# Quantised cross-attention: three score slots, one bank for turned weights, straight-line pairs, and 32-bit copies by ScalarE

## What was changed

The scores get three slots (banks 0 to 5), taken in turn, and so do the maxima and biases. The weights are turned through one bank, 6, and mixed in bank 7; half of bank 7 takes the turned q and k of the next pair, in halves, at four units of the pair. All copies out of the bank of turned weights, and of q and k, are made by ScalarE, as 32-bit words: pairs of bf16 values are copied as one float32. On VectorE the maximum of unit n+2 now comes ahead of the rounding of unit n. ScalarE copies the weights of unit n-1 behind the exponential of n+1. No loop is left: all 128 units are written out.

```diff
+    ALL = PAIRS * UNITS
+    RING, TURNED, MIXED = 3, 6, 7
...
-        top, bias = ([sb(f"{n}{i}", [128, 1]) for i in range(2)] for n in ("top", "bias"))
+        top, bias = ([sb(f"{n}{i}", [128, 1]) for i in range(RING)] for n in ("top", "bias"))
...
+        half_made, half_kept = sem("half_made"), sem("half_kept")
...
-        TURN_Q, TURN_K = 4, 6
-        ON_VECTOR = (1, 4, 7, 10, 13)
...
+        TURNS = (2, 4, 10, 12)
+        def words(t):
+            return t.bitcast(F32)
+        def who(n):
+            return n // UNITS, n % UNITS // B, n % B
+        def score_banks(n):
+            return psum[:, 2 * (n % RING) * BANK:(2 * (n % RING) + 2) * BANK]
+        def row_of(n):
+            hp, p, j = who(n)
+            return hp * 2 + p + j * HEADS
+        def half_turned():
+            return core.bank_bf(MIXED)[:, BANK:2 * BANK]
+        def halves_before(n):
+            hp, u = divmod(n, UNITS)
+            if hp >= PAIRS - 1:
+                return len(TURNS) * (PAIRS - 1)
+            return len(TURNS) * hp + sum(t < u for t in TURNS)
...
-                def shift(hp, u):
-                    p, j = u // B, u % B
-                    pool.wait_ge(top_ready, UNITS * hp + (u + 1))
-                    at = hp * 2 + p + j * HEADS
-                    nc.gpsimd.tensor_scalar(bias[u % 2][:], top[u % 2][:], q_neg[:, at:at + 1], LN255,
+                def shift(n):
+                    pool.wait_ge(top_ready, n + 1)
+                    if n >= RING:
+                        pool.wait_ge(exp_done, n - RING + 1)
+                    at = row_of(n)
+                    nc.gpsimd.tensor_scalar(bias[n % RING][:], top[n % RING][:], q_neg[:, at:at + 1], LN255,
                                             ALU.mult, ALU.add).then_inc(bias_ready, 1)
-                for hp in range(PAIRS):
-                    for u in range(UNITS):
-                        shift(hp, u)
+                for n in range(ALL):
+                    shift(n)
...
-                def turn_k(hp):
-                    pe.wait_ge(qt_kept, hp + 1)
-                    turn(k_part, core.bank_bf(7), hp, kt_made)
+                def turn_half(src, hp, half):
+                    for i in range(PER_BANK):
+                        mm = nc.tensor.transpose(half_turned()[:, i * S:(i + 1) * S],
+                                                 src[:, half * PER_BANK + i].rearrange("p h w -> p (h w)")[:, hp * 2 * HW:(hp + 1) * 2 * HW],
+                                                 core.ident_bf[:])
+                    mm.then_inc(half_made, 1)
...
-                def scores(hp, s, u, first=False):
-                    p, j = u // B, u % B
-                    if u == 0:
-                        pe.wait_ge(kt_kept, hp + 1)
-                    if not first:
-                        pe.wait_ge(exp_done, UNITS * hp + u - 1)
+                def scores(n):
+                    hp, p, j = who(n)
+                    if n == 0:
+                        pe.wait_ge(kt_kept, 1)
+                    elif n % UNITS == 0:
+                        pe.wait_ge(half_kept, len(TURNS) * hp)
+                    if n >= RING:
+                        pe.wait_ge(exp_done, n - RING + 1)
                     for half in range(HALVES):
-                        mm = nc.tensor.matmul(bank[2 * (u % 2) + half], q_t[s][:, j * S:(j + 1) * S],
-                                              k_own[s][p][:, half * BANK:(half + 1) * BANK],
+                        mm = nc.tensor.matmul(bank[2 * (n % RING) + half], q_t[hp % 2][:, j * S:(j + 1) * S],
+                                              k_own[hp % 2][p][:, half * BANK:(half + 1) * BANK],
                                               start=True, stop=True)
                     mm.then_inc(s_made, 1)
-                def turn_probs(hp, u, first=False):
-                    pe.wait_ge(round_ready, UNITS * hp + (u + 1))
-                    if u > 1:
-                        wait_kept(pe, hp, u - 2)
-                    elif not first:
-                        wait_kept(pe, hp - 1, UNITS + u - 2)
+                def turn_probs(n):
+                    pe.wait_ge(round_ready, n + 1)
+                    if n > 0:
+                        pe.wait_ge(t_kept, n)
                     for m in range(B):
-                        mm = nc.tensor.transpose(core.bank_bf(4 + u % 2)[:, m * 128:(m + 1) * 128],
-                                                 e_big[u % 2][:, m * 128:(m + 1) * 128], core.ident_bf[:])
+                        mm = nc.tensor.transpose(core.bank_bf(TURNED)[:, m * 128:(m + 1) * 128],
+                                                 e_big[n % 2][:, m * 128:(m + 1) * 128], core.ident_bf[:])
                     mm.then_inc(t_made, 1)
-                def mix(hp, u, first=False, more=True):
-                    p, j = u // B, u % B
-                    wait_kept(pe, hp, u)
-                    if j == 0 and p == 0 and not first:
-                        pe.wait_ge(pv_kept, 2 * hp - 1)
-                    if j == 0 and p == 1:
-                        pe.wait_ge(kt_kept, hp + 2 if more else hp + 1)
-                        if not more:
-                            pe.wait_ge(pv_kept, 2 * hp)
+                def mix(n):
+                    hp, p, j = who(n)
+                    pe.wait_ge(t_kept, n + 1)
+                    if j == 0 and n > 0:
+                        pe.wait_ge(pv_kept, 2 * hp + p)
+                    if halves_before(n + 1) > 0:
+                        pe.wait_ge(half_kept, halves_before(n + 1))
                     for m in range(B):
-                        mm = nc.tensor.matmul(bank[6 + p][:, j * D:(j + 1) * D], e_t[u % 2][:, m, :],
-                                              v_int[:, m, bass.ds(hp * 2 * D + p * D, D)], start=(m == 0), stop=(m == B - 1))
+                        mm = nc.tensor.matmul(bank[MIXED][:, p * B * D + j * D:p * B * D + (j + 1) * D], e_t[n % 2][:, m, :],
+                                              v_int[:, m, hp * 2 * D + p * D:hp * 2 * D + (p + 1) * D],
+                                              start=(m == 0), stop=(m == B - 1))
                     if j == B - 1:
                         mm.then_inc(pv_made, 1)
-                def pair(hp, s, first, more):
-                    for u in range(UNITS):
-                        if more and u == TURN_Q:
-                            pe.wait_ge(kt_kept, hp + 1)
-                            if not first:
-                                pe.wait_ge(pv_kept, 2 * hp)
-                            turn(q_int, core.bank_bf(7), hp + 1, qt_made)
-                        if more and u == TURN_K:
-                            turn_k(hp + 1)
-                        if u + 2 < UNITS:
-                            scores(hp, s, u + 2)
-                        elif more:
-                            scores(hp + 1, 1 - s, u + 2 - UNITS)
-                        turn_probs(hp, u, first and u < 2)
-                        if u > 0:
-                            mix(hp, u - 1, first, more)
-                        elif not first:
-                            mix(hp - 1, UNITS - 1)
+                def unit(n):
+                    hp, u = divmod(n, UNITS)
+                    if n + RING < ALL:
+                        scores(n + RING)
+                    turn_probs(n)
+                    if n > 0:
+                        mix(n - 1)
+                    if hp + 1 < PAIRS and u in TURNS:
+                        at = TURNS.index(u)
+                        turn_half(q_int if at < 2 else k_part, hp + 1, at % 2)
...
-                scores(0, 0, 0, True)
+                scores(0)
                 pe.wait_ge(q_read, 4)
-                scores(0, 0, 1, True)
+                for n in range(1, RING):
+                    scores(n)
                 turn_first(1, qt_made)
                 pe.wait_ge(qt_kept, 1)
-                pairs_of(pe, pair)
-                mix(PAIRS - 1, UNITS - 1)
+                for n in range(ALL):
+                    unit(n)
+                mix(ALL - 1)
...
-                def keep_q(hp, s):
-                    act.wait_ge(qt_made, hp + 1)
-                    nc.scalar.copy(q_t[s][:], core.bank_bf(7)).then_inc(qt_kept, 1)
-                def keep_k(hp, s):
-                    act.wait_ge(kt_made, hp + 1)
-                    nc.scalar.copy(k_own[s][0][0:HW], core.bank_bf(7)[0:HW])
-                    nc.scalar.copy(k_own[s][1][HW:2 * HW], core.bank_bf(7)[HW:2 * HW]).then_inc(kt_kept, 1)
-                def exps(hp, u):
-                    p, j = u // B, u % B
-                    act.wait_ge(bias_ready, UNITS * hp + (u + 1))
-                    nc.scalar.activation(e[u % 2][:], psum[:, 2 * (u % 2) * BANK:(2 * (u % 2) + 2) * BANK], ACT.Exp,
-                                         bias=bias[u % 2][:],
-                                         scale=q_scale[:, bass.ds(hp * 2 + (p + j * HEADS), 1)],
```

(115 more changed lines are left out.)

## The program it belongs to

```python
q = (x @ Wq + bq).reshape(1, B * N, H, hd)
kv = (cond @ Wkv + bkv).reshape(1, -1, 2, H, hd)
k, v = (kv[:, :, 0], kv[:, :, 1])
q = jnp.transpose(q * scale, (0, 2, 1, 3))      # k and v likewise
q = _fq_sym(q, axis=-1)                          # x -> clip(round(x / s), -127, 127) * s
k = _fq_sym(k, axis=-1)
v = _fq_sym(v, axis=2)
attn = jnp.einsum('bhqd,bhkd->bhqk', q, k)
attn = jax.nn.softmax(attn.astype(jnp.float32), axis=-1)
attn = _fq_unsigned(attn, axis=-1)               # s = max / 255, round(x / s) * s
out = jnp.einsum('bhqk,bhkd->bhqd', attn, v)
out = jnp.transpose(out, (0, 2, 1, 3)).reshape(B, N, C)
return out @ Wp + bp
```

## Where the time went without the edit

| what | value |
|---|---|
| time, median of 3 | 1801.89 us (1801.33 to 1802.82) |
| profiled execution, its own time | 1814.06 us |
| span of its profile | 1812.3 us |
| busy over the span | TensorE 1459.7, VectorE 1102.7, ScalarE 835.3, GpSimd 513.1 us |
| busy in 1550 to 1600 us (clock 0.92) | TensorE 33.45, VectorE 44.31, ScalarE 43.65 us |
| busy in 1600 to 1650 us (clock 0.83) | TensorE 35.23, VectorE 44.02, ScalarE 44.04 us |
| copies of q and k for a next pair, each | ScalarE 1.01 us for q, twice 1.01 us for k |
| copy of mixed values, twice a pair | VectorE 0.280 us |
| eight turns of one unit | TensorE 0.62 us at the upper clock |

### One profiled run, no edit

One profiled execution on the slowest core, in us unless ns is written; L12 is line 12 of the kernel. 1 busy time (PEld: TensorE's weight loads), 2 busy tenths in 40 slices (PEclk: granted clock), 3 DMA queues, 4 the chain that ended last, 5 costly groups with the idle time before them and its releaser, 6 DMA issues. The chain is left out here.

```text
span 1812.3 us, 28768 instructions
## 1 busy us (share of the span) xinstructions
PE 1459.7 (81%) x10767; PEld 992.3 (55%) x10823; DVE 1102.7 (61%) x1838; ACT 835.3 (46%) x1703; POOL 513.1 (28%) x720
## 2 busy tenths in 40 slices
PE   6739999999986578979998869999997567676535
PEld 4427777778874233344444657777776344444323
DVE  4778888986425557546523233334335888888866
ACT  3336555664433245531101014434443788988734
POOL 1699999998801610000000000000001111111100
PEclk9869999998778679979999989999998898988867
DMA  3221333213110440033231420001000000000000
GB/s 91 76 50 27 77 83 82 56 34 85 31 36 15 59 64 11 2 113 102 82 101 50 145 81 25 30 23 35 23 26 18 1 2 1 0 0 0 1 0 24
DMA packets 88873, 79.80 MB, mean 44 GB/s; under 512 B 57311, under 2 KB 71775, under 8 KB 88559
## 3 DMA queue, kind: packets, MB, share of 16 engines
q1 hardware_dynamic: 88271, 78.07, 16.7%
q10 hardware_dynamic: 504, 0.41, 0.2%
HBM read 64.43 MB, written 7.47 MB: 40 GB/s over the span
## 5 line engine op out<-in xcount | busy, mean ns | idle before, releaser
L426 POOL TENSOR_TENSOR a_x_blocks<-a_x_blocks,a_xt_blocks 64x31 f32<-64x31 f32 (+15 forms) x248 | 198.1, 799 | 19.4
L421 POOL TENSOR_TENSOR a_xt_blocks<-a_l_blocks,a_x_blocks 64x31 f32<-64x31 f32 (+15 forms) x248 | 176.3, 711 | 64.0 <-DMA a_l_blocks<-delta_blocks 44.1
L2182 PE MATMUL psum<-c_xw,c_w_qkv 128*128 128x512 f32 x384 | 165.3, 593 | 0.0
L2830 ACT ACTIVATE e_e<-psum,e_bias,e_q_scale 128x1024 f32<-128x1024 f32 x128 | 154.6, 1208 | 22.6 <-POOL e_bias L2681 21.3
L2934 DVE TENSOR_REDUCE e_top<-psum 128x1 f32<-128x1024 f32 x128 | 156.2, 1221 | 10.0 <-PE psum L2716 8.7
L2672 POOL MEMSET e_k_own<- 64x1024 bf16 x4 | 3.8, 945 | 554.7 <-POOLq L62 554.5
L2716 PE MATMUL psum<-e_k_own,e_q_t 128*128 128x512 bf16 x215 | 79.1, 439 | 64.2 <-ACT e_e L2830 60.4
L2681 POOL TENSOR_SCALAR e_bias<-e_top,e_q_neg 128x1 f32<-128x1 f32 x128 | 53.2, 415 | 261.7 <-DVE e_top L2934 261.7
L2182 PEld LDWEIGHTS psum<-c_xw,c_w_qkv 128*128 128x128 f32 x384 | 72.8, 190 | 91.2 <-issue 90.9
L2728 PEld LDWEIGHTS psum<-ident_bf,e_e_big 128*128 128x128 bf16 x1024 | 66.6, 106 | 102.3 <-DVE e_e_big L2939 99.7
L2412 PE MATMUL psum<-x_chan,d_w_qkv 128*128 128x512 f32 x256 | 116.3, 598 | 0.0
(11 more groups left out here) (431 smaller groups left out, 3202.6 us busy)
## 6 DMA issues: line engine op xcount, KB each, us to landing
a_alpha<-delta_alpha SPq DMA_DIRECT2D x16, 512.0 KB, 5.2
c_mix<-expert_weights SPq DMA_DIRECT2D x16, 512.0 KB, 4.1
c_aw<-expert_weights SPq DMA_DIRECT2D x16, 512.0 KB, 3.9
c_w_qkv<-in_expert_qkv SPq DMA_DIRECT2D x16, 384.0 KB, 4.6
d_w_qkv<-in_heads_qkvo SPq DMA_DIRECT2D x16, 384.0 KB, 3.2
b_stack<-b_parts SPq DMA_DIRECT2D x90, 64.0 KB
a_w_qk<-in_delta_heads SPq DMA_DIRECT2D x8, 256.0 KB, 4.3
a_w_v<-in_delta_heads SPq DMA_DIRECT2D x8, 256.0 KB, 5.6
```

The source lines that it names most:

```text
L421: gp.tensor_tensor(outer[here, 0:below, 0:j + 1], l_blocks[here, j, j + 1:].unsqueeze(2).broadcast_to([LANES, below, j + 1]), x_blocks[her ...
L426: gp.tensor_tensor(x_blocks[here, j + 1:, 0:j + 1], x_blocks[here, j + 1:, 0:j + 1], outer[here, 0:below, 0:j + 1], ALU.subtract).then_inc ...
L2182: mm = nc.tensor.matmul(bank[2 * kind + half][:], w_slot[p][:, kind, ct, :], xw[p][:, ct, cols(half)], start=False, stop=True, skip_group_ ...
L2830: nc.scalar.activation(e[u % 2][:], psum[:, 2 * (u % 2) * BANK:(2 * (u % 2) + 2) * BANK], ACT.Exp, bias=bias[u % 2][:], scale=q_scale[:, b ...
```

## Forecast, written ahead of the run

VectorE was taken to set the pace: 1.945 us per unit plus small handoffs make 2.04 us against 2.31, saving 34 us over 127 units, less 2 us for filling and draining. Predicted 1770 us, between 1757 and 1787.

## Timing with the edit

Run time went down by 1.0%.

The changed kernel takes 1782.89 us (median of 4, 1778.84 to 1787.07) against 1801.61 us (4 runs): a ratio of 0.9897, 95% interval 0.987 to 0.9924. It is 18.7 us faster, about three fifths of the 32 us forecast, and inside the range given.

What follows compares the result with a forecast made beforehand.

Steps and rivals of the forecast that it cites:

- VectorE's load: Last cross-attention stage: without the 0.68 us copies, VectorE's maximum, rounding and small copies were put at 1.945 us per unit.
- filling and draining: At the ends of the last cross-attention stage: a longer chain was to cost 2 us of the 34 us gained.
- The copies: ScalarE's copies of turned weights: as 512 words 0.586 us each, so ScalarE makes all sixteen and has 1.92 us per unit.
- The pace of 2.04 us: Per unit of the last cross-attention stage: VectorE sets the pace, 1.945 us plus small handoffs, 0.27 us less than before.
- The third slot: A third pair of score banks gives scores a whole unit's head start, so VectorE's wait on scores should go.
- The single bank: Turned weights' one bank: turn, copy, turn takes about 0.62 + 0.586 us and two handoffs, under 1.95 us.
- TensorE's clock: Slower case, chance 0.05: at the lower clock TensorE needs 2.8 us per unit; most of the stage so gives 1820 us.
- The loop: Removing the loop, with all units written out, was counted as nothing.

## Looking back

### Why the direction was right and the gain two fifths short

The forecast was 1770 us with a gain of 32 us, and 1782.9 us came, a gain of 18.7 us. The main cause of the gain is the 32-bit words, with which ScalarE can make all the copies: the two-slot kernel with nothing but all its copies made by ScalarE as words takes 1782.6 us, as much as the whole change, and the changed kernel with its copies as bf16 again takes 1833.4 us. The words with VectorE still making its five copies in sixteen were not run. The main cause of the shortfall is waits inside VectorE's own queue, which its new order brought in: with the copy of mixed values moved behind the next maximum, and nothing else, the time is 1757.7 us, 25 us less.

That the time still fell inside the range is in part luck, since two terms were off in opposite ways. Over 127 units VectorE's load was put 27 us too high (1.945 against 1.73 us) and what comes on top of it 36 us too low (0.095 against 0.38 us). The remaining 9 us, and 2.6 us more for filling and draining, are the gap between the 32 us forecast and the 20.5 us of the traces.

**The copies, right.** The step was that as 512 words ScalarE's copy would take 0.586 us in place of 1.008 us, and that this lets ScalarE do all sixteen of a pair, freeing VectorE. It took 0.579 us. The Trainium skill, "ScalarE: Activation LUTs", section "Step-by-step: what each stage is for", gives ScalarE 0.833 ns for an element, for fp32 and bf16 alike. The trace agrees: 0.43 us less for 512 elements fewer, 0.84 ns each. So the gain was in the number of elements, not in their width. A part of it was not in the forecast's picture. It spread the q and k copies evenly over sixteen units; in the trace before, the two k copies of 1.01 us stand in a row ahead of an exponential, and that one unit of a pair takes 4.14 us. With words and two slots it takes 2.72 us, which is 9.9 us over seven pairs.

**VectorE's load, too high.** The sum took the mean durations of maximum and rounding, 1.221 + 0.689 us, and some small copies to 1.945 us per unit. Neighbouring records overlap, however: maxima and roundings that wait for nothing start 1.13 and 0.60 us behind one another, 1.73 us per unit. The profile before already had such steps beside others of 2.3 us. The Trainium skill, "Perfetto Trace Analysis", section "Optimizing Scalar/DVE Operations", says that the latency in the profile is longer than the time that an operation keeps its engine, as the write acknowledgement overlaps with the next one. The trace agrees, with about 0.09 us for each operation.

**The pace of 2.04 us, the step that failed.** It added small handoffs, 0.1 us a unit, to a mean load. Measured were 2.11 us, made of units without a wait at 1.73 us and a few very long ones. Fifteen times VectorE reached the small copy of mixed values, placed ahead of a maximum and a rounding that were ready, and stood still 1.1 to 1.2 us until TensorE had mixed; each such step takes 3.1 to 3.2 us. At seven pair ends the first scores of the next pair waited 1.5 to 2.0 us for the copy of its second k half, which was turned only one unit earlier, and the unit with the first k half was held up by 1.1 us more in most pairs. Of VectorE's idle time between 1405 and 1675 us, 17.1 us were for mixed values, 22.9 us for scores and 1.4 us for an exponential. These places can be read off the diff: the forecast counted operations and did not ask of each new wait whether what it waits for is finished when the queue comes to it. Moving the small copy took a pair from 34.2 to 31.1 us; turning k one unit earlier as well took it to 30.1 us, and the program from 1757.7 to 1753.2 us, where the intervals of the two ratios overlap.

**The third slot, right in its mechanism, without net effect.** It was to take away the wait of maxima on scores, read as the wait that made up the last 0.15 to 0.2 us of a unit. Before the change that wait was the smaller one, 8.7 us, against 24.8 us in which roundings waited for an exponential, which itself waits for scores, maximum and bias. The second is what went, to 1.4 us; waits on scores rose to 22.9 us, at other places. In units without a wait the two-slot kernel with words has steps of 1.8 and 2.3 us where the changed kernel has 1.73. But both need 268 us for the 128 units, since the long units give it back. With the small copy moved and k turned earlier the three-slot kernel needs 237.5 us. No two-slot kernel was run with those places mended, so what the third slot is worth by itself is not shown.

**The single bank, right as far as it goes.** Turn, copy, turn was said to fit in a unit. TensorE does wait for the copies, 39.4 us in all, yet this does not set the pace: with the small copy moved it waits 50.4 us, and VectorE still starts nine units of sixteen 1.73 us apart. What it adds to the others, of 1.87 to 2.07 us, was not separated.

**TensorE's clock, a part of the loss.** It was named as the way to end slower, with 2.8 us for a unit's turns, mixes and scores at the lower level for most of the stage. It came in part: between 1450 and 1650 us the granted clock was 0.90 to 0.93, and eight turns after an idle stretch of TensorE took 1.01 us in place of 0.62. A whole unit of TensorE at the lower level, with the granted clock at 0.50, took 2.02 us from turns to turns, so 2.8 us was too high a price; yet it is more than VectorE's 1.73 us. With the wait of VectorE gone the granted clock was 0.95 between 1425 and 1500 us and 1.00 from there to 1650 us. The gain, 25 us, exceeded the 17.1 us of waits that had been taken away, and idle time of VectorE ahead of maxima fell too, from 23.6 to 18.0 us. With 16-bit copies the clock was 0.75 to 0.79. What share the clock has of those 25 us was not separated.

**Filling and draining, too small.** 2 us were set aside. The way from the stage ahead to the first rounding is 1.1 us longer, and from the last rounding to the end 3.5 us. Of these, 1.6 us lie ahead of the last copy of mixed values: the last turns and copies now run one behind another through one bank at the lower rate (turns of 1.01 us at the end against 0.62). The stage's final projection took 8.4 us from first to last start against 6.6, but this need not be the change's: with the small copy moved, and the end of the stage otherwise the same, it took 6.6 us, and the way from the last rounding to the end was 1.7 us longer than before in place of 3.5.

**The loop, counted as nothing.** No run undid it alone. In the trace before, the step between roundings from one iteration of the loop to the next was 2.28 us, within 0.01 us of the same step inside an iteration, so there was nothing to see that it cost.

### What to carry to other kernels

Count a copy by its elements: where both sides can be read as 32-bit words, half the elements is nearly half the time. When a ring is made longer or a load lighter, look in each engine's queue for the operation that waits for work still under way while ready work stands behind it; here a copy of 0.29 us in the wrong place made its unit 3.1 to 3.2 us long, against 2.07 us in the right one. For an engine that will be full, take the distance between starts in a stretch without idle time as the cost of a unit, not the sum of durations.

### What the runs showed of the hardware beside that

GpSimd's bias of 128 values is 0.27 us by itself and 0.64 us where a rounding of VectorE runs beside it; in the changed kernel, where each rounding follows its maximum at once, the mean rose from 0.420 to 0.640 us. The Trainium skill, "SBUF — State Buffer", section "Who interferes with whom", has GpSimd and VectorE share a pair of ports that VectorE's two-port modes take for a whole instruction. The trace agrees in that the bias of such units ends after the rounding does. What it cost was not separated: in the changed kernel exponentials waited 31.8 us for biases, in 38 places, but a rounding waited for an exponential only once, for 1.4 us.

In the kernel with the small copy moved this is one row beside another (timeline of GpSimd at a rounding, and beside a small copy):

```profile
1535.22 0.64 POOL L2693 TENSOR_SCALAR e_bias<-e_top,e_q_neg 128x1 f32<-128x1 f32 x1 [1.10 <-DVE e_top L2939]
...
1536.96 0.27 POOL L2693 TENSOR_SCALAR e_bias<-e_top,e_q_neg 128x1 f32<-128x1 f32 x1 [1.10 <-DVE e_top L2939]
```
